# Late weight tiles' low parts, and the ranks, masks and weights of two routers, moved in a hand-ordered kernel

## The chip, the cores and the metric

The kernel runs on one core of one Trainium2 chip. The metric is device time in microseconds (us) of one execution, as the median of several. Besides it there is one execution recorded by the profiler, whose trace gives start and length of every instruction.

## What is computed

One layer of a small vision transformer, for 16 images of 3 x 96 x 96 pixels: patches of 16 x 16 are embedded (37 tokens an image with the class token, 256 features), then follow attention and a feed-forward part with a router, each behind a layer norm and with a residual.

```python
h = _L0_tok_ref(x, ...)                                  # patches, class token, positions
h = h + _L0_attn_ref(_layernorm(h), wq, wk, wv, wo)      # rotary, softmax over the 37 tokens of an image
h = h + _L0_ffn_ref(_layernorm(h), ...)
# _L0_ffn_ref, E = 8 experts, the best 2 of a token, rank R = 16, F = 1024, SCALE = 2:
probs = softmax(x @ gate_w.T);  vals, idx = top_k(probs, 2);  rw = vals / sum(vals)
d1 = einsum('enr,efr->enf', einsum('nd,erd->enr', x, A1), B1) * SCALE     # d3 with A3, B3
act = silu((x @ w_gate.T)[None] + d1) * ((x @ w_up.T)[None] + d3)
out = einsum('ne,enf->nf', weight, act) @ w_down.T
z = einsum('enf,erf->enr', act, A2)
out = out + einsum('ne,enr,edr->nd', weight, z, B2) * SCALE
```

## The kernel before

Products that have to be near fp32 are made of three passes: each operand is split into a high part (rounded to the matmul's reduced fp32 form) and a low part (what is left), and `product` issues hi x hi, hi x lo and lo x hi. So every tile of weights and every activation needs a high part, made by ScalarE (ACT) as a copy, and a low part, made by VectorE (DVE) as a subtraction. The names end in `_hi` and `_lo`.

The images are taken in two halves, h = 0 with 6 images (222 tokens) and h = 1 with 10 (370 tokens). The feed-forward part has 8 tiles of 128 features (FT = 8), so there are 16 steps n = 0 to 15, step n on half n // 8 and tile n % 8. Attention of half 1 is spread over the steps 2 to 7 of half 0. No scheduler is at work: each engine (TensorE = PE, ACT, VectorE = DVE, GpSimd = POOL, SyncE = SP) has a list of calls in the program, runs it strictly in that order, and waits on semaphores. So an instruction that waits holds up all that is behind it on its engine.

A step n is on PE: `common(n, 0)` (gate, 6 matmuls), `slot_part(n, 0, 0)` (3 matmuls, ends the gate of the best expert, slot 0), `common(n, 1)` and `slot_part(n, 0, 1)` (the same for the up projection), `slot_part(n, 1, 0)` and `slot_part(n, 1, 1)` (slot 1, the second expert, added in place into the same PSUM bank), and the products of an earlier step, `first_ranks` and `down` (1 and 3 products). Between them ACT makes `silu(n, slot)` from the gate, DVE multiplies by the up projection (`gated`, tile act_ring), POOL weighs slot 1 (`weigh_second`) and adds the two (`mix`, tile mix_ring), and ACT and DVE split the sum (`mix_hi_part`, `mix_lo_part`, tiles mixr). `slot_part(n, 1, 1)` waits for `gated(n, 0)`, `common(n + 1, 0)` waits for `silu(n, 1)` and `common(n + 1, 1)` for `gated(n, 1)`.

A router of half h runs ahead of step 8h. PE makes `router(h)` (logits) and `rank_products(h)` (the products with A1 and A3, one for w = 0 and one for w = 1). DVE makes `logits_of` and `choose` (which expert is first and second, tile chosen, then the difference of the two logits, gap). PE spreads chosen over the experts' ranks (`spread_masks`), ACT copies that to `mask`, and copies the ranks to `ranks_r_hi` and, unrounded, to `ranks`; POOL subtracts the two (`ranks_lo_part`). DVE multiplies ranks by masks, eight multiplications that make `slot_r` (`slot_inputs(h, s)`, four for each slot s), of which the slot parts of step 8h wait for two each. From gap, ACT makes a tanh and DVE the two weights of a token (`weigh`, tiles slot_w and slot_wx), PE spreads them (`spread_weights`), ACT copies them (`weight_copy`), and POOL needs them from then on.

The low parts of the eight weight tiles (`tile_lo(t)`, three chunks of 384 columns each, line 604) lie between other work of DVE; `common(t, 0)` waits for all three of tile t. At two places, ahead of `slot_part(1, 1, 0)` and of `common(7, 0)`, PE is given filler matmuls on zeros (`keep_warm`, 7 and 15, 512 columns each).

Of the kernel before, what the change touches and what calls it, by code (L numbers as in the profile page):

```python
# [19 lines left out]
P = 128  # L20
# [60 lines left out]
def vit_block(nc, front, x1, qk_w, value_w, rest_w, ffn_w, const1, const2, out):  # L81
    ctx = ExitStack()
    with ctx:
# [53 lines left out]
        ranks = sb("ranks", [P, 2, MAX_TOK])  # L137
# [73 lines left out]
        ranks_hi, ranks_raw, ranks_lo = sem("ranks_hi_ready"), sem("ranks_copied"), sem("ranks_lo_ready")  # L211
# [9 lines left out]
        down_mm, low1_mm, lowm_mm = sem("down_mm"), sem("low1_mm"), sem("lowm_mm")  # L221
# [5 lines left out]

        low = ranks
# [34 lines left out]
        def mask_bank(h, s):  # L263
            return bank[((3, 4), (2, 4))[h][s]]
# [63 lines left out]
        def _(pool):  # L328
# [65 lines left out]
            ranks_lo_part(0)  # L394
            second_mask(0)
            for n in range(NS - 1):
                if n == 2:
                    rotated_queries(1)
                elif n == 6:
                    inv_std("b1", 0, GROUPS[1])  # L400
                elif n == FT:
                    ranks_lo_part(1)
                    second_mask(1)
                weigh_second(n)
                if n == 0:
                    inv_std("a1", 0, GROUPS[1])
                mix(n)

        @block.scalar
        def _(act):  # L410
# [148 lines left out]
            xT_hi_part("a1")  # L559
            silu(2, 0)  # L560
            for g in range(GROUPS[1]):
                keep_resid(1, g)
            scale_resid(0)
            mix_hi_part(1)
            silu(2, 1)
            act_hi_part(2)
            for n in range(3, NS):
                silu(n, 0)
                if n != FT:
                    mix_hi_part(n - 1)  # L570
                silu(n, 1)
# [6 lines left out]
                elif n == FT - 1:  # L578
                    xT_hi_part("b1")
# [817 lines left out]
```

## Time and profile before

| | us |
|---|---|
| median of 3 runs (lowest, highest) | 165.67 (165.56, 166.61) |
| the profiled execution's own time | 165.28 |
| its span, first to last instruction | 163.5 |
| PE busy (share of the span) | 151.4 (93%) |
| VectorE busy | 92.5 (57%) |
| ScalarE busy | 62.0 (38%) |
| GpSimd busy | 39.5 (24%) |

The span is what the trace shows; the 1.8 us that the execution's time has above it lie around it. Matmuls are pipelined, one begins while the one ahead still runs, so a matmul's length in the trace is longer than the distance to the next, and the distance of two starts is what it costs in a dense stretch. Granted clock is the share of TensorE's full speed (2.4 GHz) that the chip allowed; 0.5 is 1.2 GHz.

### The profile page before, as it was taken

What the parts mean: (1) busy time and instruction counts of PE and PEld (TensorE: products, weight loads), DVE (VectorE), ACT (ScalarE), POOL (GpSimd) and SP (SyncE); (2) the same over time, 40 slices, a digit from 0 to 9 for tenths busy, and PEclk for the clock granted to TensorE, in tenths of its full rate; (3) what the DMA queues carried; (4) which work ended last, traced back from release to release, by engine and by line L of the source; (5) the groups of instructions that cost most, each with busy time, mean ns of one, the idle gap of its engine ahead of it and who ended that gap; (6) DMA issues with size and microseconds to landing.
All of it is one profiled execution on the core that took longest, in us unless ns stands there. A gap on an engine that the chain in (4) does not pass through costs nothing. (4 is left out here: it accounts for less than half of the span.)

```text
span 163.5 us, 2607 instructions
## 1 busy us (share of the span) xinstructions
PE 151.4 (93%) x958; PEld 131.7 (81%) x958; DVE 92.5 (57%) x237; ACT 62.0 (38%) x145; POOL 39.5 (24%) x58
## 2 busy tenths in 40 slices
PE   6999999998898999999998996799999999999972
PEld 2775966595777999988848895688999999999950
DVE  0045989879975586385795578923604423323462
ACT  3019489444366122493202333147312233233210
POOL 2011701031431533121160305104404134134000
PEclk9999999999999999999999999569999999999999
DMA  5999993000000000000000000000001000000002
GB/s 160 336 390 421 414 412 153 2 0 0 4 0 2 0 4 0 0 4 0 0 2 0 6 0 0 0 0 0 4 0 56 0 4 0 0 0 2 0 0 93
DMA packets 3884, 10.09 MB, mean 62 GB/s; under 512 B 416, under 2 KB 1952, under 8 KB 3872
## 3 DMA queue, kind: packets, MB, share of 16 engines
q1 hardware_dynamic: 3872, 9.93, 16.0%
q8 instruction: 7, 0.11, 0.3%
q14 instruction: 5, 0.04, 0.1%
HBM read 9.32 MB, written 0.61 MB: 61 GB/s over the span
## 5 line engine op out<-in xcount | busy, mean ns | idle before, releaser
L790 DVE TENSOR_TENSOR act_ring<-bank,act_ring 128x222 f32<-128x222 f32 (+1 forms) x32 | 14.9, 466 | 44.6 <-PE bank L977 43.4
L370 POOL TENSOR_TENSOR act_ring<-act_ring,weight 128x222 f32<-128x222 f32 (+1 forms) x15 | 13.7, 912 | 62.6 <-DVE act_ring L790 55.2
L506 ACT ACTIVATE act_ring<-bank 128x222 f32<-128x222 f32 (+1 forms) x32 | 13.4, 417 | 36.3 <-PE bank L977 36.0
L975 PE MATMUL bank<-slot_r_hi,ffn_hi 128*128 128x222 f32 (+1 forms) x64 | 21.3, 333 | 3.0 <-DVE slot_r_lo L779 2.6
L975 PE MATMUL bank<-xT_hi,ffn_hi 128*128 128x222 f32 (+1 forms) x64 | 20.2, 316 | 1.6 <-DVE ffn_lo L604 1.0
L977 PE MATMUL bank<-slot_r_hi,ffn_lo 128*128 128x222 f32 (+1 forms) x64 | 20.1, 314 | 0.0
L976 PE MATMUL bank<-slot_r_lo,ffn_hi 128*128 128x222 f32 (+1 forms) x64 | 20.1, 313 | 0.0
L976 PE MATMUL bank<-xT_lo,ffn_hi 128*128 128x222 f32 (+1 forms) x64 | 19.5, 304 | 0.0
L977 PE MATMUL bank<-xT_hi,ffn_lo 128*128 128x222 f32 (+1 forms) x64 | 19.4, 303 | 0.0
L975 PEld LDWEIGHTS bank<-slot_r_hi,ffn_hi 128*128 128x128 f32 x64 | 12.6, 196 | 4.8 <-DVE slot_r_lo L779 3.5
L975 PE MATMUL bank<-mixr_hi,ffn_hi 128*128 128x222 f32 (+1 forms) x48 | 14.8, 309 | 0.9 <-DVE mixr_lo L801 0.9
L604 DVE TENSOR_TENSOR ffn_lo<-ffn_raw,ffn_hi 128x384 fp32r<-128x384 f32 x24 | 15.5, 692 | 0.0
L975 PEld LDWEIGHTS bank<-xT_hi,ffn_hi 128*128 128x128 f32 x64 | 12.2, 191 | 3.0 <-issue 2.1
L976 PE MATMUL bank<-mixr_lo,ffn_hi 128*128 128x222 f32 (+1 forms) x48 | 14.6, 304 | 0.0
L977 PE MATMUL bank<-mixr_hi,ffn_lo 128*128 128x222 f32 (+1 forms) x48 | 14.5, 302 | 0.0
L514 ACT ACTIVATE actr_hi<-act_ring 128x222 fp32r<-128x222 f32 (+1 forms) x16 | 7.2, 453 | 18.5 <-PE bank L977 18.5
L977 PEld LDWEIGHTS bank<-slot_r_hi,ffn_lo 128*128 128x128 f32 x64 | 12.7, 199 | 0.0
L976 PEld LDWEIGHTS bank<-slot_r_lo,ffn_hi 128*128 128x128 f32 x64 | 12.7, 198 | 0.0
L976 PEld LDWEIGHTS bank<-xT_lo,ffn_hi 128*128 128x128 f32 x64 | 12.4, 193 | 0.0
L977 PEld LDWEIGHTS bank<-xT_hi,ffn_lo 128*128 128x128 f32 x64 | 12.2, 191 | 0.0
L378 POOL TENSOR_TENSOR mix_ring<-act_ring 128x222 f32<-128x222 f32 (+1 forms) x15 | 10.9, 729 | 2.2 <-issue 0.5
L521 ACT ACTIVATE mixr_hi<-mix_ring 128x222 fp32r<-128x222 f32 (+1 forms) x16 | 7.2, 450 | 10.0 <-POOL mix_ring L378 7.7
(164 smaller groups left out, 324.6 us busy)
## 6 DMA issues: line engine op xcount, KB each, us to landing
ffn_raw<-ffn_w SPq DMA_DIRECT2D x8, 576.0 KB, 11.6
front_sb<-front SPq DMA_DIRECT2D x6, 239.0 KB, 3.9
x_sb<-x SPq DMA_DIRECT2D x1, 555.0 KB, 7.1
valout<-value_w SPq DMA_DIRECT2D x1, 512.0 KB, 6.4
qkw_raw<-qk_w SPq DMA_DIRECT2D x2, 256.0 KB, 6.7
rest<-rest_w SPq DMA_DIRECT2D x1, 392.0 KB, 7.5
x_sb<-x SPq DMA_DIRECT2D x1, 370.0 KB, 6.4
out<-yT SPq DMA_DIRECT2D x2, 185.0 KB, 1.9
```

What stands on the lines that cost most here:

```text
L370: nc.gpsimd.tensor_tensor(at, at, weight[h][:, 1, :], ALU.mult).then_inc(act2w, 1)
L378: nc.gpsimd.tensor_tensor(mix_ring[:, n % 2, 0:size], act_ring[:, n % 2, 0, 0:size], act_ring[:, n % 2, 1, 0:size], ALU.add).then_inc(mixe ...
L506: nc.scalar.activation(act_ring[:, n % 2, slot, 0:TOK[n // FT]], up_bank(n, 0), ACT.Silu).then_inc((silu1, silu2)[slot], 1)
L514: nc.scalar.activation(actr[n % 2][0][:, 0:size], act_ring[:, n % 2, 0, 0:size], ACT.Copy).then_inc(act_hi, 1)
L521: nc.scalar.activation(mixr[n % 2][0][:, 0:size], mix_ring[:, n % 2, 0:size], ACT.Copy).then_inc(mix_hi, 1)
L604: nc.vector.tensor_tensor(ffn_lo[t][:, at], ffn_raw[t][:, at], as_f32(ffn_hi[t][:, at]), ALU.subtract).then_inc(t_lo[t], 1)
L790: nc.vector.tensor_tensor(at, up_bank(n, 1), at, ALU.mult).then_inc((act1, act2)[slot], 1)
L975: nc.tensor.matmul(dst, w[0], x[0], start=start, stop=False, skip_group_check=open_bank)
L976: nc.tensor.matmul(dst, w[0], x[1], start=False, stop=False, skip_group_check=open_bank)
L977: return nc.tensor.matmul(dst, w[1], x[0], start=False, stop=stop, skip_group_check=open_bank)
```

## The change

- `tile_lo` of the tiles 4 to 7 moves on DVE: tile 4's first two chunks from step 0 to behind the first rotation of half 1 in step 2, tile 5 into the steps 3 and 4, tile 6 into step 4 behind `top_scores(1)`, tile 7 from step 6 to the end of step 4.
- Both fillers of PE go.
- `ranks_lo_part` moves from POOL to DVE, behind the choice of the experts, and reads the ranks from PSUM; ACT's unrounded copy `ranks` goes, and the high part of w = 0 waits for its own product alone. The rest of `choose` becomes `score_gap`, behind it.
- `spread_masks` moves ahead of `common(8h, 1)` on PE; for half 0 the masks get banks 5 and 6. The eight multiplications of `slot_inputs` stand in a row in both halves. `weigh` moves behind `gated(8h, 0)`, `spread_weights` into step 1 and step 9, and so do the copies of the weights and what POOL does with them. For half 0 two `embedded_stats` move behind `gated`.
- ACT loads the table for Silu ahead of `xT_hi_part("b0")` and not between the router and `silu(0, 0)`; `scale_resid(1)` moves to step 9.
- The layer norm of half 1 (`normalise`, `keep_resid`, the transposes of "a1") is put one step later, between the parts of step 2, and needs the copies of two groups only; the transposes of "b1" move ahead of `slot_part(7, 1, 1)`, its splits ahead of `silu(7, 1)` and `gated(7, 1)`.
- `act_hi_part` waits for `first_ranks` of two steps earlier (first_mm), not for its `down`. `apart_bf` is made ahead of the rotation.

```diff
@@ vector, steps 3 to 7
             act_lo_part(3)
+            tile_lo(5, (0, 1))
             gated(4, 0)
             mix_lo_part(3)
+            tile_lo(5, (2,))
             top_scores(1)
+            tile_lo(6)
             gated(4, 1)
             act_lo_part(4)
-            tile_lo(5)
-            tile_lo(6)
+            tile_lo(7)
             gated(5, 0)
...
             act_lo_part(6)
-            tile_lo(7)
             normalise(1)
             gated(7, 0)
             mix_lo_part(6)
+            xT_lo_part("b1")
             gated(7, 1)
             act_lo_part(7)
-            xT_lo_part("b1")
             mix_lo_part(FT - 1)
             logits_of(1)
             choose(1)
-            weigh(1)
+            ranks_lo_part(1)
+            score_gap(1)
             slot_inputs(1, 0)
             slot_inputs(1, 1)
-            for n in range(FT, NS):
+            gated(FT, 0)
+            weigh(1)
+            gated(FT, 1)
+            act_lo_part(FT)
+            for n in range(FT + 1, NS):
                 gated(n, 0)
...
+            def ranks_lo_part(h):
+                for w in range(2):
+                    dve.wait_ge(ranks_hi, 2 * h + w + 1)
+                    at = slice(w * MAX_TOK, w * MAX_TOK + TOK[h])
+                    nc.vector.tensor_tensor(ranks_r[1][:, at], rank_bank(h, w), as_f32(ranks_r[0][:, at]),
+                                            ALU.subtract).then_inc(ranks_lo, 1)
@@ scalar
+            act.wait_ge(s_warm, 1)
+            nc.scalar.activation(warm[:], zeros[:, 0:1], ACT.Silu).then_inc(s_warm, 1)
             xT_hi_part("b0")
             tile_hi(7)
-            ranks_copy(0)
+            ranks_hi_part(0)
             mask_copy(0)
             gap_to_tanh(0)
-            act.wait_ge(s_warm, 1)
-            nc.scalar.activation(warm[:], zeros[:, 0:1], ACT.Silu).then_inc(s_warm, 1)
             silu(0, 0)
-            weight_copy(0)
             silu(0, 1)
             act_hi_part(0)
             silu(1, 0)
+            weight_copy(0)
+            silu(1, 1)
             normalise(1, 0)
             normalise(1, 1)
+            silu(2, 0)
+            keep_resid(1, 2)
+            keep_resid(1, 3)
+            xT_hi_part("a1")
             mix_hi_part(0)
-            silu(1, 1)
+            silu(2, 1)
             act_hi_part(1)
...
@@ tensor
             common(0, 0)
+            spread_masks(0)
             common(0, 1)
-            spread_masks(0)
             embedding_end(1, (KX - 1,), (0, 1))
             slot_part(0, 0, 0)
             slot_part(0, 0, 1)
+            slot_part(0, 1, 0)
             embedding_end(1, (KX - 1,), (2, 3))
-            slot_part(0, 1, 0)
-            spread_weights(0)
             slot_part(0, 1, 1)
             common(1, 0)
             slot_part(1, 0, 0)
+            spread_weights(0)
             common(1, 1)
             slot_part(1, 0, 1)
-            keep_warm(7, bank[6])
             slot_part(1, 1, 0)
             slot_part(1, 1, 1)
+            common(2, 0)
+            slot_part(2, 0, 0)
             transpose_rows("a1")
-            for n in range(2, FT):
-                if n == FT - 1:
-                    keep_warm(15, bank[6])
+            common(2, 1)
+            slot_part(2, 0, 1)
+            slot_part(2, 1, 0)
+            queries_keys(1, 0)
+            first_ranks(0)
+            down(0)
+            slot_part(2, 1, 1)
+            for n in range(3, FT):
...
             common(FT, 0)
+            spread_masks(1)
             common(FT, 1)
             first_ranks(FT - 1)
             down(FT - 1)
-            spread_masks(1)
-            slot_part(FT, 0, 0)
-            slot_part(FT, 0, 1)
-            spread_weights(1)
-            slot_part(FT, 1, 0)
-            slot_part(FT, 1, 1)
+            for w in range(2):
+                slot_part(FT, 0, w)
+            for w in range(2):
+                slot_part(FT, 1, w)
             for n in range(FT + 1, NS):
                 common(n, 0)
+                if n == FT + 1:
+                    spread_weights(1)
                 slot_part(n, 0, 0)
```

VectorE before, from the maxima of half 1's scores (neg_top1) to step 7: ffn5_lo, ffn6_lo and ffn7_lo are the low parts of weight tiles, the rows with act_ring<-bank7 are `gated`, xnorm_b1 is the layer norm of half 1.

```order
L679 TENSOR_REDUCE neg_top1<-bank5 37x1
L790 TENSOR_TENSOR act_ring<-bank7,act_ring 128x222
L795 TENSOR_TENSOR actr0_lo<-act_ring,actr0_hi 128x222
L604 TENSOR_TENSOR ffn5_lo<-ffn5_raw,ffn5_hi 128x384 x3
L604 TENSOR_TENSOR ffn6_lo<-ffn6_raw,ffn6_hi 128x384 x3
...
L795 TENSOR_TENSOR actr0_lo<-act_ring,actr0_hi 128x222
L604 TENSOR_TENSOR ffn7_lo<-ffn7_raw,ffn7_hi 128x384 x3
L724 TENSOR_SCALAR xnorm_b1<-resid1,moments_b1,rstd_b1 111x256 x3
```

VectorE in the change, from the end of step 3 to the end of step 4.

```order
L796 TENSOR_TENSOR actr1_lo<-act_ring,actr1_hi 128x222
L594 TENSOR_TENSOR ffn5_lo<-ffn5_raw,ffn5_hi 128x384 x2
L791 TENSOR_TENSOR act_ring<-bank7,act_ring 128x222
L802 TENSOR_TENSOR mixr1_lo<-mix_ring,mixr1_hi 128x222
L594 TENSOR_TENSOR ffn5_lo<-ffn5_raw,ffn5_hi 128x384
L664 TENSOR_REDUCE neg_top1<-bank5 111x3
L669 TENSOR_REDUCE neg_top1<-bank5 37x1
L594 TENSOR_TENSOR ffn6_lo<-ffn6_raw,ffn6_hi 128x384 x3
L791 TENSOR_TENSOR act_ring<-bank7,act_ring 128x222
L796 TENSOR_TENSOR actr0_lo<-act_ring,actr0_hi 128x222
L594 TENSOR_TENSOR ffn7_lo<-ffn7_raw,ffn7_hi 128x384 x3
```

Tile 7 now stands in step 4, ahead of the attention's sums and statistics of half 1, and no longer behind them.

VectorE before, from the choice of half 1's experts to step 8: slot_w1 and slot_wx1 are `weigh(1)`, slot_r1 are the products of ranks and masks.

```order
L754 SCALAR_TENSOR_TENSOR chosen1<-place,chosen1 111x512
L756 SCALAR_TENSOR_TENSOR second<-place,logits1 111x32
L758 TENSOR_REDUCE best<-second 111x4
L759 TENSOR_TENSOR gap1<-best 111x4
L765 TENSOR_SCALAR slot_w1<-gap_tanh1 111x4
...
L770 COPY slot_wx1<-slot_w1 111x1024
L779 TENSOR_TENSOR slot_r1_hi<-ranks_r_hi,mask1 128x370
L779 TENSOR_TENSOR slot_r1_lo<-ranks_r_lo,mask1 128x370
...
L790 TENSOR_TENSOR act_ring<-bank7,act_ring 128x370 x2
```

The same place in the change.

```order
L751 SCALAR_TENSOR_TENSOR chosen1<-place,chosen1 111x512
L730 TENSOR_TENSOR ranks_r_lo<-bank5,ranks_r_hi 128x370
L730 TENSOR_TENSOR ranks_r_lo<-bank6,ranks_r_hi 128x370
L757 SCALAR_TENSOR_TENSOR second<-place,logits1 111x32
L759 TENSOR_REDUCE best<-second 111x4
L760 TENSOR_TENSOR gap1<-best 111x4
L780 TENSOR_TENSOR slot_r1_hi<-ranks_r_hi,mask1 128x370
L780 TENSOR_TENSOR slot_r1_lo<-ranks_r_lo,mask1 128x370
...
L791 TENSOR_TENSOR act_ring<-bank7,act_ring 128x370
L766 TENSOR_SCALAR slot_w1<-gap_tanh1 111x4
```

The two ranks' low parts are new here, and the weights stand behind the eight multiplications and the first `gated` of step 8.

TensorE before, at the end of step 7's `down` and the masks of half 1 (chosen1).

```order
L975 MATMUL bank1<-mixr1_hi,ffn7_hi 128x222
L976 MATMUL bank1<-mixr1_lo,ffn7_hi 128x222
L977 MATMUL bank1<-mixr1_hi,ffn7_lo 128x222
L1142 MATMUL bank2<-ident_bf,chosen1 128x111 x3
L1142 MATMUL bank2<-ident_bf,chosen1 128x37
L1142 MATMUL bank4<-ident_bf,chosen1 128x111 x3
L1142 MATMUL bank4<-ident_bf,chosen1 128x37
L975 MATMUL bank0<-slot_r1_hi,ffn0_hi 128x370
```

TensorE in the change, at the same masks.

```order
L985 MATMUL bank0<-xT1_hi,ffn0_lo 128x370
L1148 MATMUL bank2<-ident_bf,chosen1 128x111 x3
L1148 MATMUL bank2<-ident_bf,chosen1 128x37
L1148 MATMUL bank4<-ident_bf,chosen1 128x111 x3
L1148 MATMUL bank4<-ident_bf,chosen1 128x37
L983 MATMUL bank7<-xT1_hi,ffn0_hi 128x370
L984 MATMUL bank7<-xT1_lo,ffn0_hi 128x370
```

The masks stand between the two halves of `common` of step 8, so that `common(8, 1)`, `first_ranks(7)` and `down(7)` are behind them.

## Rows read from the trace of the kernel before

**Rows 1.** The page: TensorE's busy time, and its granted clock in 40 slices.

```profile
PE 151.4 (93%) x958; PEld 131.7 (81%) x958; DVE 92.5 (57%) x237; ACT 62.0 (38%) x145; POOL 39.5 (24%) x58
PEclk9999999999999999999999999569999999999999
```

**Rows 2.** Timeline of PE, steps 0 to 2: start, length, what; idle before.

```profile
38.15 0.37 PE L975 MATMUL bank<-slot_r_hi,ffn_hi 128*128 128x222 f32 x1 [0.39 <-DVE slot_r_lo L779]
...
42.55 0.37 PE L975 MATMUL bank<-xT_hi,ffn_hi 128*128 128x222 f32 x1 [0.58 <-ACT act_ring L506]
...
44.66 1.69 PE L984 MATMUL bank<-zeros 128*128 128x512 bf16 x7
...
47.30 0.98 PE L1039 MATMUL bank<-ident_r,xnorm_a 111*128 111x111 f32 x8
...
51.23 0.41 PE L975 MATMUL bank<-xT_hi,qkw_hi 128*128 128x370 f32 x1 [0.76 <-issue]
```

**Rows 3.** Timeline of PE, the starts of steps 5 and 7.

```profile
71.62 0.34 PE L975 MATMUL bank<-xT_hi,ffn_hi 128*128 128x222 f32 x1 [0.38 <-DVE ffn_lo L604]
...
82.40 3.41 PE L984 MATMUL bank<-zeros 128*128 128x512 bf16 x15
86.41 0.34 PE L975 MATMUL bank<-xT_hi,ffn_hi 128*128 128x222 f32 x1 [0.60 <-DVE ffn_lo L604]
```

**Rows 4.** Timeline of PE, the second router: masks, slot parts, weights, step 9.

```profile
100.03 0.82 PE L1142 MATMUL bank<-ident_bf,chosen 111*128 111x111 bf16 x8
103.11 0.68 PE L975 MATMUL bank<-slot_r_hi,ffn_hi 128*128 128x370 f32 x1 [2.26 <-DVE slot_r_lo L779]
...
105.12 2.01 PE L1153 MATMUL bank<-ident_r,slot_wx 111*128 111x111 f32 x8
...
109.81 0.33 PE L975 MATMUL bank<-xT_hi,ffn_hi 128*128 128x370 f32 x1
109.98 0.34 PE L976 MATMUL bank<-xT_lo,ffn_hi 128*128 128x370 f32 x1
```

**Rows 5.** Windows: length, busy us of PE, PEld, DVE, ACT, POOL, clock, DMA.

```profile
34.87:56.25 21.38, 19.28 (x139) 16.10 (x138) 15.65 (x46) 10.19 (x31) 7.51 (x10) 1.00 0.00 1
100.85:103.11 2.26, 0.01 (x1) 0.01 (x1) 1.87 (x4) 0.85 (x2) 0.84 (x1) 0.91 0.00 0
103.11:109.07 5.96, 5.96 (x20) 4.95 (x21) 3.12 (x7) 1.16 (x3) 0.00 (x0) 0.50 0.00 0
```

**Rows 6.** Timeline of DVE: low parts of tiles, xT of half 1, the second router.

```profile
31.23 1.48 DVE L604 TENSOR_TENSOR ffn_lo<-ffn_raw,ffn_hi 128x384 fp32r<-128x384 f32 x3
...
43.13 1.87 DVE L604 TENSOR_TENSOR ffn_lo<-ffn_raw,ffn_hi 128x384 fp32r<-128x384 f32 x2
...
48.82 0.99 DVE L646 TENSOR_TENSOR xT_lo<-bank,xT_hi 128x370 fp32r<-128x370 f32 x2 [0.57 <-ACT xT_hi L443]
...
94.72 0.21 DVE L731 TENSOR_REDUCE logits<-bank 111x24 f32<-111x48 f32 x1 [0.79 <-PE bank L1118]
...
96.96 0.69 DVE L754 SCALAR_TENSOR_TENSOR chosen<-place,chosen 111x512 bf16<-111x512 f32 x1
...
101.86 1.19 DVE L779 TENSOR_TENSOR slot_r_lo<-ranks_r_lo,mask 128x370 fp32r<-128x370 f32 x1
...
105.24 0.53 DVE L779 TENSOR_TENSOR slot_r_lo<-ranks_r_lo,mask 128x370 fp32r<-128x370 f32 x1
```

**Rows 7.** Timeline of ACT (three rows) and POOL (two): table load, masks, weighing.

```profile
30.23 0.60 ACT L443 ACTIVATE xT_hi<-bank 128x222 fp32r<-128x222 f32 x2 [1.51 <-PE bank L1039]
...
36.74 1.28 ACT L548 ACT_TABLE_LOAD   x1
...
100.88 0.85 ACT L480 ACTIVATE mask<-bank 128x370 f32<-128x370 f32 x2 [1.80 <-PE bank L1142]
...
110.08 1.14 POOL L370 TENSOR_TENSOR act_ring<-act_ring,weight 128x370 f32<-128x370 f32 x1 [7.43 <-ACT weight L486]
111.36 0.84 POOL L378 TENSOR_TENSOR mix_ring<-act_ring 128x370 f32<-128x370 f32 x1
```

More of the change, by code:

```diff
@@ L136, in vit_block @@
         chosen = [sb(f"chosen{h}", [GR, 2, GROUPS[h], EXPERTS, RANK], BF16) for h in parts]
-        ranks = sb("ranks", [P, 2, MAX_TOK])
+        low = sb("low", [P, 2, MAX_TOK])
         ranks_r = pair("ranks_r", 2 * MAX_TOK)
@@ L226, in vit_block @@
         ident = as_f32(ident_r[:])
-        low = ranks
         def tok_psum(h, g):
@@ L553, in _ @@
             silu(1, 0)
+            weight_copy(0)
+            silu(1, 1)
             normalise(1, 0)
             normalise(1, 1)
+            silu(2, 0)
+            keep_resid(1, 2)
+            keep_resid(1, 3)
+            xT_hi_part("a1")
             mix_hi_part(0)
-            silu(1, 1)
+            silu(2, 1)
             act_hi_part(1)
[L559 to L562, printed above, removed]
+            keep_resid(1, 0)
+            keep_resid(1, 1)
             scale_resid(0)
+            act_hi_part(2)
             mix_hi_part(1)
-            silu(2, 1)
-            act_hi_part(2)
             for n in range(3, NS):
@@ L755, in choose, with score_gap @@
                                                op0=ALU.is_equal, op1=ALU.subtract).then_inc(chosen_ready, 1)
+            def score_gap(h):
+                groups = GROUPS[h]
+                at = place[:, 0:groups]
                 link(nc.vector.scalar_tensor_tensor(out=second[:, 0:groups], in0=at, scalar=1.0, in1=logits[h][:],
@@ L771, in weigh, with slot_inputs @@
                                       ).then_inc(slots_ready, 1)
-            def slot_inputs(h, s):
+            def slot_inputs(h, s, ways=range(2)):
                 dve.wait_ge(mask_ready, 2 * h + s + 1)
-                for w in range(2):
+                for w in ways:
                     for i, ready in enumerate((ranks_hi, ranks_lo)):
@@ L865, in _ @@
             dve.wait_ge(ld_const2, 16)
+            nc.vector.tensor_copy(apart_bf[:], cst2[:, C_OWN:C_ALL]).then_inc(s_apart, 1)
             rotate(0, 0)
@@ L868, in _ @@
             rotated_keys(0)
-            nc.vector.tensor_copy(apart_bf[:], cst2[:, C_OWN:C_ALL]).then_inc(s_apart, 1)
             tile_lo(0, (0, 1))
@@ L885, in _ @@
             choose(0)
+            ranks_lo_part(0)
+            score_gap(0)
             slot_inputs(0, 0)
+            slot_inputs(0, 1)
+            gated(0, 0)
             dve.wait_ge(s_blank, 1)
@@ L889, in _ @@
             embedded_stats(1, 1)
-            slot_inputs(0, 1)
             weigh(0)
-            gated(0, 0)
-            for g in (2, 3):
-                embedded_stats(1, g)
+            gated(0, 1)
+            embedded_stats(1, 2)
+            embedded_stats(1, 3)
             for g in range(GROUPS[1]):
@@ L897, in _ @@
             spread_of("a1", 0, GROUPS[1])
-            gated(0, 1)
             act_lo_part(0)
-            tile_lo(4, (0, 1))
+            gated(1, 0)
             shift_of(1, 0, GROUPS[1])
             normalise_embedded(2)
+            gated(1, 1)
             normalise_embedded(3)
-            gated(1, 0)
-            mix_lo_part(0)
-            gated(1, 1)
-            act_lo_part(1)
             xT_lo_part("a1")
             gated(2, 0)
+            mix_lo_part(0)
+            act_lo_part(1)
+            rotate(1, 0)
+            tile_lo(4, (0, 1))
             mix_lo_part(1)
-            rotate(1, 0)
             gated(2, 1)
```

83 lines of the change are left out of this document (34 added, 49 removed).

## Prediction

> **What bounds the kernel now.** I read first the busy shares and the clock: TensorE is busy for 93% of the span, no other engine above 57%, so the time is TensorE's matmuls plus what TensorE loses [rows 1]. The chain of work that ended last covers the last few microseconds only, so I went through TensorE's timeline and asked of each start whether it lies further from the one before than in a dense stretch, where 370 columns come every 0.17 us (109.81 to 109.98) [rows 4]. Losses lie close together in three places and nowhere else after the first 35 us.
>
> Place 1, steps 0 to 2: waits of 0.39, 0.58 and 0.76 us, and seven fillers [rows 2]. Place 2, steps 5 and 7: 0.38 us for tile 5's low part; then fifteen fillers and 0.60 us for tile 7's, together 4.01 us from 82.40 to 86.41 [rows 3]. Place 3, the second router: the masks are issued at 100.03, then TensorE stands for 2.26 us until VectorE has multiplied ranks by masks [rows 4], and its clock falls: 0.50 granted, the lower of the two levels (1.2 GHz), for the 5.96 us of the next window, after 1.00 all through the work before the wait [rows 5, 1]. A filler is no useful work: where it stands, TensorE would have waited, so that it goes is worth nothing unless what was waited for comes earlier.
>
> **Place 2, part by part.** The low parts of tile 7 stood behind the attention's statistics of half 1. They now stand at the end of step 4, where VectorE waited for TensorE. A chunk takes 0.49 us in one row and 0.93 in another [rows 6], so the six chunks of tiles 6 and 7 cost 3.0 to 5.6 us there, and even the longer figure leaves tile 7 ready more than 8 us ahead of step 7, since steps 5 and 6 lie between (71.62 to 82.40 is 10.8 us) [rows 3]. What they delay is `gated(4, 1)` and `gated(5, 0)`, for which TensorE comes only after `values(1)` and most of step 5. Next late would be `gated(6, 1)`, which `common(7, 1)` needs: VectorE has it behind the statistics as before, and my walk through the new order puts it level with TensorE's arrival. So 4.0 goes, and of tile 5's wait 0.4 with the slower first matmul behind it: **4.5 us**, bounds 3.9 and 4.6.
>
> **Place 1.** The window from the end of `common(0, 0)` to the start of step 3 is 21.38 us, with 19.28 busy, of which 1.69 is fillers [rows 5, 2]. So 2.10 idle and 1.69 fillers, 3.8 us, can go; the slower first matmul behind each wait (0.41 us at 51.23 against 0.33 at 109.81, both of 370 columns) [rows 2, 4] and the smaller gaps between kinds of work I estimate at 0.7 for the seven or so places. What comes in its place, by following VectorE's new list: `spread_masks(0)` now arrives 0.2 ahead of chosen; `slot_part(0, 1, 0)` 0.3 ahead of its multiplication; `slot_part(1, 1, 1)` 0.35 ahead of `gated(1, 0)`, which has the statistics of half 1 in front; and the queries of half 1 wait for xT. That one goes from the start of the transposes to the second xT low part, 47.30 to 49.81, 2.5 us before [rows 2, 6]; the new order has step 2's up projection and two slot parts, 2.2 us with the transposes' own 0.98, to cover it, and leaves 0.5 with ACT's two copies in front. In step 3 `gated(2, 1)` stands behind two chunks of tile 4, which cost 1.0 or 1.9: a wait of 0 or 0.45, I take 0.2. Together 1.55. The table load, 1.28 us and its dummy, leaves the path to the first Silu [rows 7]; it falls into ACT's 1.51 us idle ahead of xT's copies, which it just fits; uncovered it would cost the router up to 0.1. Ranks' low parts on VectorE instead of ACT and POOL cost two short operations there and take two copies from ACT. Earlier `apart_bf` takes 0.2 off the first scores, before this window. Net 4.5 - 1.55 + 0.2, **3.1 us**, bounds 2.0 and 4.3.
>
> **Place 3.** What can go: the 2.26 us wait, and the low clock. The 5.96 us hold twelve matmuls of 370 columns and eight transposes [rows 5]; the twelve would take 12 x 0.17 = 2.04 at the full clock, the transposes half of 1.94 (105.12 to 107.06), so 3.0 and a saving of 2.9; with the rest of the recovery 3.1. Sum 5.4.
>
> What comes. First, masks: from the start of logits to the end of chosen VectorE needs 96.96 + 0.69 - 94.72 = 2.93 us [rows 6]. TensorE has rank products and `common(8, 0)`, eighteen matmuls, 3.06 us, ahead of the masks, so it would hardly wait, if logits began at once. They stand behind `mix_lo_part(7)`, though, and that chain is now longer: xT's copy, silu(7, 1), gated, POOL's two, ACT's and VectorE's splits, some 4 us behind the transposes, while TensorE's own way there (`slot_part(7, 1, 1)`, `first_ranks`, `down`, router) is 3. So logits come about 1 us late: a wait of 1.2, between 0.1 and 1.3. Second, the slot inputs: the eight multiplications start 0.45 us apart ((105.24 - 101.86 - 1.19 + 0.53) / 6 = 0.45, the contended one set aside) [rows 6], 0.9 a slot part where TensorE needs 0.51. Ahead of them VectorE has the ranks' low parts (two of 0.5) and the gap (0.6); ACT has the masks in 0.85 [rows 7], covered by these. TensorE has `common(8, 1)`, `first_ranks(7)` and `down(7)`, 2.4 us, behind the masks: the first two slot parts find their inputs, the third waits 0.4 and the fourth 0.8, with `gated(8, 0)` in front of it. Third, the weights of half 1 come in step 9: copy, POOL's 1.14 and 0.84 [rows 7], ACT's split, and silu(9, 1) behind it: 4.2 us after the transposes, against TensorE's 3.5: 0.7. Sum 3.1, bounds 1.5 and 4.2. Net **2.3 us**, bounds 1.2 and 3.9.
>
> **Sum.** 4.5 + 3.1 + 2.3 = 9.9 us, from the profiled execution's own 165.28: **155.4 us**. That execution lies 0.4 below the median of the three runs, which I leave in the range. The bounds give 165.28 - 12.8 = 152.5 and 165.28 - 7.1 = 158.2. Steps 10 to 15 and the tail are the same work in the same order and move as they are.
>
> **Rivals.**
>
> The clock falls again at the second router. For it: the clock fell there, and of the 2.26 us wait some 1.2 + 0.4 + 0.8 are left, now as three waits with dense work between. Against it: waits of 0.39 to 0.76 us leave the clock at 1.00 in place 1, the one of 0.76 at 51.23 with the last filler 5 us behind it [rows 2, 5]. Price 3.0 us: 158.4. The Trainium skill, TensorE: Matmul & The Clock Gate, section A second HAM failure mode: psum-queue depth-cycling, says that short pauses between groups of matmuls, if frequent enough, make the clock swing between its levels; it speaks for this rival, and against giving up the fillers. By it 158.4 and more; by the trace, whose clock stays at 1.00 through place 1's short waits, 155.4. Chance 0.15.
>
> The waits come out longer, 2 to 4 us more in all, since my walk lets each wait end at once and VectorE's chains meet POOL's work: a chunk of 0.93 where I count 0.49, a multiplication of 1.19 for 0.53 [rows 6]. Chance 0.15, 157.4 to 159.5.
>
> The slots and the masks come sooner, and TensorE keeps its waits under 0.3: 151.5 to 152.5, chance 0.1.
>
> Slower than before. Mechanism: without the seven fillers the waits in steps 0 to 2 bring the clock down early, and the short waits that follow keep it at 0.50. At that level the work of the 5.96 us window takes twice its 3.0, so every microsecond of full-speed work costs 1 more; to eat up 9.9 us, ten such microseconds have to run at the low level, thus steps 1 and 2 and more; down to the router it would be 50 us more. Against it: 0.39, 0.58 and 0.76 us within 13 us did not move the clock before [rows 2, 5]. Chance 0.03, from 166 up. That the change does nothing (each wait only changes its name) would need 9.9 us of new waits, or low parts that are again behind what they were behind; the order shows tile 7 elsewhere. Chance 0.02.
>
> **How the numbers follow.** Forecast (152.5 to 157.4) 0.55, the rivals 0.15, 0.15, 0.1, 0.03 and 0.02. The range leaves out the slower half of the longer waits, half of the sooner ones, and the last two: 152.0 to 158.7. One per cent, 1.7 us, is about what a measurement of this kernel can tell from no change: faster 0.95, same 0.02, slower 0.03.
>
> **What the new profile would show.** A span near 153.6; no fillers after the first eight; no wait of a `common` for a tile's low part; step 7 starting some 7 to 8 us earlier than 86.41, step 3 some 3 earlier than 56.25; at the second router waits of TensorE for chosen (about 1), for slot_r and for act_ring, each under 1.3, and a granted clock of 1.00 there in place of 0.50; in step 9 a wait of about 0.7 for ACT's silu. I am wrong if the clock dips at the router or in steps 0 to 2, if `common(7, 1)` waits for `gated(6, 1)` by more than half a microsecond, or if logits start more than 1.5 us after the router's last matmul.

## The result, and the profile after

The changed kernel takes 155.44 us (median of 4, 155.06 to 155.68), the kernel before 165.62 beside it (163.83 to 166.61): ratio 0.9474, 95% interval 0.9422 to 0.9527. The forecast was 155.4 us with a range of 152.0 to 158.7. The profiled executions are 155.06 (span 153.3) against 165.28 (163.5). Executions of one kernel differ in whether and where TensorE's clock falls, so the mean granted clock stands beside a time below where that matters.

The page of the changed kernel answers to [rows 1]: TensorE's busy share is the same 93% of a shorter span, 22 instructions fewer, which are the fillers, and no slice under 9 in the clock.

```profile
PE 142.6 (93%) x936; PEld 126.2 (82%) x936; DVE 91.7 (60%) x241; ACT 61.1 (40%) x141; POOL 35.9 (23%) x54
PEclk9999999999999999999999999999999999999999
```

TensorE's timeline of the changed kernel (start, length, what; idle before) answers to [rows 2 to 4]: the last product of half 0's values, steps 0 to 3, the start of step 7, then the second router to step 10.

```profile
19.90 0.28 PE L985 MATMUL bank<-vo_hi,xT_lo 128*111 128x256 f32 x1
...
37.86 0.34 PE L983 MATMUL bank<-slot_r_hi,ffn_hi 128*128 128x222 f32 x1 [0.20 <-ACT act_ring L492]
...
43.48 0.37 PE L983 MATMUL bank<-slot_r_hi,ffn_hi 128*128 128x222 f32 x1 [0.22 <-DVE act_ring L791]
...
47.76 0.41 PE L983 MATMUL bank<-xT_hi,qkw_hi 128*128 128x370 f32 x1 [0.22 <-issue]
...
54.23 0.37 PE L983 MATMUL bank<-xT_hi,ffn_hi 128*128 128x222 f32 x1 [0.63 <-DVE act_ring L791]
...
78.85 0.27 PE L983 MATMUL bank<-xT_hi,ffn_hi 128*128 128x222 f32 x1
...
90.70 0.82 PE L1148 MATMUL bank<-ident_bf,chosen 111*128 111x111 bf16 x8 [0.82 <-DVE chosen L751]
...
95.24 0.41 PE L983 MATMUL bank<-slot_r_hi,ffn_hi 128*128 128x370 f32 x1 [0.15 <-ACT act_ring L492]
...
96.39 0.41 PE L983 MATMUL bank<-slot_r_hi,ffn_hi 128*128 128x370 f32 x1 [0.40 <-DVE act_ring L791]
...
98.00 1.25 PE L1159 MATMUL bank<-ident_r,slot_wx 111*128 111x111 f32 x8
...
103.52 0.44 PE L983 MATMUL bank<-xT_hi,ffn_hi 128*128 128x370 f32 x1 [0.56 <-ACT act_ring L492]
```

Step 7 starts without a wait, 7.56 us earlier than the 86.41 of [rows 3]. The weights' transposes take 1.25 us where they took 2.01 [rows 4]. Four waits of 0.15 to 0.82 us stand where one of 2.26 stood [rows 4]; a fifth, of 0.21 at 102.19, stood in step 9 before as well. One new wait, at 54.23, is larger than any forecast for step 3. The windows (length, busy us of PE, PEld, DVE, ACT, POOL, clock, DMA) answer to [rows 5]: the first went from 21.38 to 18.04 us, and behind the start of the masks the clock is 1.00, where it was 0.50 behind the 2.26 us wait.

```profile
34.39:52.43 18.04, 17.38 (x132) 15.32 (x131) 14.60 (x47) 8.78 (x26) 5.29 (x8) 1.00 0.01 1
...
90.70:96.98 6.28, 5.73 (x38) 4.93 (x39) 6.10 (x19) 2.30 (x6) 0.00 (x0) 1.00 0.00 0
96.98:103.52 6.54, 5.77 (x33) 4.77 (x32) 2.37 (x5) 2.15 (x6) 2.62 (x3) 1.00 0.00 1
```

VectorE's timeline of the changed kernel answers to [rows 6]: around the wait at 54.23, tile 7's low parts, and the second router.

```profile
50.98 1.81 DVE L594 TENSOR_TENSOR ffn_lo<-ffn_raw,ffn_hi 128x384 fp32r<-128x384 f32 x2
52.72 1.16 DVE L802 TENSOR_TENSOR mixr_lo<-mix_ring,mixr_hi 128x222 fp32r<-128x222 f32 x1
53.80 0.38 DVE L791 TENSOR_TENSOR act_ring<-bank,act_ring 128x222 f32<-128x222 f32 x1
...
66.20 2.34 DVE L594 TENSOR_TENSOR ffn_lo<-ffn_raw,ffn_hi 128x384 fp32r<-128x384 f32 x3
...
87.41 0.39 DVE L802 TENSOR_TENSOR mixr_lo<-mix_ring,mixr_hi 128x222 fp32r<-128x222 f32 x1 [1.74 <-ACT mixr_hi L507]
87.71 0.20 DVE L721 TENSOR_REDUCE logits<-bank 111x24 f32<-111x48 f32 x1
...
89.95 0.69 DVE L751 SCALAR_TENSOR_TENSOR chosen<-place,chosen 111x512 bf16<-111x512 f32 x1
```

Tile 7's low parts end at 68.5, over 10 us ahead of step 7. The router's logits start right behind `mixr_lo`, which waited 1.74 us for ACT.

Where the time came from is best read from starts: the first matmul of step n in TensorE's timeline, one kernel beside the other. "Front" is the time to the last product of half 0's values, the row at 19.90 above. All columns are one profiled execution each, in us; the labels are those of the experiments below.

| stretch | before | after | e3 | e4 | e5 | e10 | e8 |
|---|---|---|---|---|---|---|---|
| front | 20.46 | 19.90 | 20.27 | 20.09 | 20.83 | 20.15 | 19.79 |
| to step 0 | 13.74 | 13.82 | 13.76 | 13.72 | 13.75 | 13.72 | 13.58 |
| steps 0 to 3 | 28.11 | 25.65 | 25.67 | 28.11 | 25.64 | 28.12 | 24.77 |
| steps 4 to 6 | 24.10 | 19.48 | 24.09 | 19.94 | 19.47 | 19.93 | 19.65 |
| step 7, router's products | 10.25 | 9.85 | 12.35 | 10.80 | 9.86 | 9.86 | 9.85 |
| steps 8 to 10 | 26.23 | 23.99 | 23.97 | 26.24 | 26.33 | 25.27 | 22.44 |
| step 11 to the end | 40.61 | 40.61 | 40.59 | 40.60 | 40.62 | 40.55 | 40.62 |

The change gained 2.46 us in place 1, 4.62 in place 2, 0.40 in step 7 and 2.24 in place 3, 9.72 together. The other 0.48 of the 10.20 between the two spans is the front (0.56, less 0.08 lost up to step 0). No part of the change explains it: with the front of before untouched it ended at 20.46, 19.93, 19.80, 20.09 and 20.15 in five traces, and with that of the change at 19.79 to 20.83 in seven.

### The profile page after: what moved, and what is told of

The parts are those of the page before. It is cut to its first block and busy times, and to the rows that moved or that the text cites. A ratio compares the mean times of both kernels' runs of the same rounds, so it can differ in the third digit from the quotient of the medians.

```text
span 153.3 us, 2557 instructions
## 1 busy us (share of the span) xinstructions
PE 142.6 (93%) x936; PEld 126.2 (82%) x936; DVE 91.7 (60%) x241; ACT 61.1 (40%) x141; POOL 35.9 (23%) x54
## 5 line engine op out<-in xcount | busy, mean ns | idle before, releaser
L358 POOL TENSOR_TENSOR act_ring<-act_ring,weight 128x222 f32<-128x222 f32 (+1 forms) x15 | 13.2, 883 | 56.8 <-DVE act_ring L791 43.4
L983 PE MATMUL bank<-slot_r_hi,ffn_hi 128*128 128x222 f32 (+1 forms) x64 | 20.5, 320 | 1.2 <-DVE act_ring L791 0.8
L984 PE MATMUL bank<-slot_r_lo,ffn_hi 128*128 128x222 f32 (+1 forms) x64 | 19.4, 303 | 0.0
L985 PE MATMUL bank<-slot_r_hi,ffn_lo 128*128 128x222 f32 (+1 forms) x64 | 19.4, 303 | 0.0
L983 PEld LDWEIGHTS bank<-slot_r_hi,ffn_hi 128*128 128x128 f32 x64 | 12.1, 190 | 3.0 <-DVE slot_r_lo L780 1.1
L985 PEld LDWEIGHTS bank<-slot_r_hi,ffn_lo 128*128 128x128 f32 x64 | 12.2, 190 | 0.0
L984 PEld LDWEIGHTS bank<-slot_r_lo,ffn_hi 128*128 128x128 f32 x64 | 12.1, 190 | 0.0
L802 DVE TENSOR_TENSOR mixr_lo<-mix_ring,mixr_hi 128x222 fp32r<-128x222 f32 (+1 forms) x16 | 8.1, 509 | 3.8 <-ACT mixr_hi L507 3.8
```

The source lines that it names most:

```text
L358: nc.gpsimd.tensor_tensor(at, at, weight[h][:, 1, :], ALU.mult).then_inc(act2w, 1)
L802: nc.vector.tensor_tensor(mixr[n % 2][1][:, 0:size], mix_ring[:, n % 2, 0:size], as_f32(mixr[n % 2][0][:, 0:size]), ALU.subtract).then_inc ...
L983: nc.tensor.matmul(dst, w[0], x[0], start=start, stop=False, skip_group_check=open_bank)
L984: nc.tensor.matmul(dst, w[0], x[1], start=False, stop=False, skip_group_check=open_bank)
L985: return nc.tensor.matmul(dst, w[1], x[0], start=False, stop=stop, skip_group_check=open_bank)
```

## The experiments

**Fillers left out of the kernel before (e1).**

```
-            keep_warm(7, bank[6])
...
-                if n == FT - 1:
-                    keep_warm(15, bank[6])
```

> The kernel before with its seven and its fifteen fillers taken out and nothing else changed. If the fillers only kept the clock up, taking them out alone gains nothing: the waits for the layer norm in step 1 and for tile 7 stay, each ends when it did, and without fillers the clock may fall in the wait of about 4.0 us ahead of step 7, since one of 2.26 us was enough at the second router. Then the time is 165.6 to 169. If instead the fillers themselves were part of the loss, the time falls by up to 1.5 us, to 164.

Measured: 168.15 us, ratio to before 1.0181 (1.0119 to 1.0243), mean clock 0.95 to 0.96 against 0.98 of most executions of before. TensorE's timeline, then the windows:

```profile
46.38 0.37 PE L975 MATMUL bank<-slot_r_hi,ffn_hi 128*128 128x222 f32 x1 [1.71 <-DVE act_ring L790]
...
88.11 0.41 PE L975 MATMUL bank<-xT_hi,ffn_hi 128*128 128x222 f32 x1 [3.85 <-DVE ffn_lo L604]
```

```profile
50.00:54.00 4.00, 4.00 (x18) 3.91 (x17) 0.78 (x2) 2.50 (x8) 0.00 (x0) 0.50 0.00 0
...
88.11:92.00 3.89, 3.89 (x20) 3.89 (x21) 1.14 (x4) 0.63 (x2) 0.00 (x0) 0.56 0.00 0
```

The waits are as long as fillers and rest were together, and each is followed by a low clock. So the fillers hid no work, but they were worth 2.65 us (168.15 less the 165.5 of before beside it) as long as the waits were there. In the profiled pair steps 0 to 3 lose 2.19 and step 7 1.62, while steps 8 to 10, where the clock fell in both, take 0.88 less.

**Fillers at the second router of the kernel before (e2).**

```
             spread_masks(1)
+            keep_warm(10, bank[6])
```

> The kernel before with ten fillers more, ahead of the first slot part of step 8, into PSUM bank 6, inside the wait of 2.26 us at the second router. The ten take about 2.1 us there, so the wait is not longer, and only the clock can move. If the low clock costs 3.1 us there, as the prediction has it, the granted clock stays at 1.00 and the time falls by about 3 to 162.5. If the low clock is mostly hidden behind VectorE's multiplications of ranks and masks, the time stays within 1 us of 165.6.

Measured: 163.63 us, ratio 0.9894 (0.9853 to 0.9935), 1.000 or 0.997 in nine of ten executions. TensorE's timeline, then the window:

```profile
101.80 2.33 PE L984 MATMUL bank<-zeros 128*128 128x512 bf16 x10
...
105.65 1.24 PE L1153 MATMUL bank<-ident_r,slot_wx 111*128 111x111 f32 x8
```

```profile
104.13:108.17 4.04, 3.88 (x21) 2.80 (x20) 3.12 (x7) 1.01 (x3) 0.00 (x0) 1.00 0.00 0
```

The fillers fill the 2.26 us wait [rows 4] and delay nothing: the first slot part starts 6.45 us behind step 8 in both kernels. From the first slot part to step 9 it is 4.04 us, against 5.96 [rows 5]: the low clock there cost 1.9 to 2.0 us (steps 8 to 10 take 24.21 here), not the 3.1 of the forecast. At the full clock the second slot part starts 0.46 us behind the matmul ahead of it (104.57 to 105.03), not 0.17: it waits for VectorE's multiplications, one per 0.45 us, and part of the gain is lost to that.

The trace is that of the tenth execution, 164.57 us at 0.989. Its clock fell at another place, behind the router's products of 8 and 16 columns, with no wait above 0.59 us in the 8 us before. Step 7 and the router's products take 11.78 us there, 1.5 more than before. TensorE's timeline, then the window:

```profile
92.72 0.23 PE L1117 MATMUL bank<-gate,xT_hi 128*111 128x16 f32 x1 [0.23 <-issue]
```

```profile
94.00:96.00 2.00, 2.00 (x12) 2.00 (x11) 1.66 (x7) 0.00 (x0) 0.00 (x0) 0.51 0.00 0
```

So a long wait is not the only thing that the clock has fallen behind here. It was back at 1.00 in step 8, so the reading of the fillers stands.

**Place 2 undone (e3) and alone (e4).** e3 is the changed kernel with the low parts of tiles 5 to 7 back, without fillers; e4 the kernel before with those low parts moved and the fifteen fillers left out. Only lines added are shown.

```
 e3:         act_lo_part(4)          e4:         act_lo_part(3)
+            tile_lo(5)              +            tile_lo(5, (0, 1))
+            tile_lo(6)                           gated(4, 0)
             gated(5, 0)                          ...
...                                  +            tile_lo(6)
             act_lo_part(6)                       gated(4, 1)
+            tile_lo(7)                           act_lo_part(4)
             normalise(1)            +            tile_lo(7)
```

> The changed kernel with the low parts of tiles 5, 6 and 7 put back where they were (5 and 6 behind act_lo_part(4), 7 behind act_lo_part(6)), still without fillers. If place 2 of the prediction is worth 4.5 us by itself, the time rises by 4.5 to 160, and by up to 3 more if the clock falls in the wait, which no filler covers now. If the low parts only moved a wait from one place to another, it stays within 1 us of 155.4.

> The kernel before with the low parts of tiles 5, 6 and 7 placed as in the change and the fifteen fillers taken out; the other places stay. If place 2 is worth 4.5 us and independent of the others, the time falls by 4.5 to 161. If VectorE's added work in steps 3 and 4 delays what TensorE waits for (gated, the scores), 1 to 2 us less.

Measured: e3 162.55 us, 7.1 above the changed kernel; e4 161.66, ratio to before 0.9790 (0.9731 to 0.9849), 3.8 below the 165.5 of before beside it. TensorE's wait for tile 7 in e3 with the window behind it, and what e4 waits for instead:

```profile
83.79 0.53 PE L982 MATMUL bank<-xT_hi,ffn_hi 128*128 128x222 f32 x1 [3.84 <-DVE ffn_lo L594]
```

```profile
83.79:90.00 6.21, 6.21 (x34) 6.21 (x35) 1.83 (x6) 0.64 (x2) 0.00 (x0) 0.59 0.00 0
```

```profile
73.70 0.37 PE L976 MATMUL bank<-slot_r_hi,ffn_hi 128*128 128x222 f32 x1 [0.39 <-ACT act_ring L506]
...
86.07 0.37 PE L976 MATMUL bank<-slot_r_hi,ffn_hi 128*128 128x222 f32 x1 [0.34 <-DVE act_ring L790]
```

In e4 steps 4 to 6 win 4.16 us, and step 7 gives 0.55 back, with a wait ahead of `slot_part(7, 1, 1)` for `gated(7, 0)`, which VectorE has behind the layer norm of half 1. VectorE's timeline, e4 and then the changed kernel, whose TensorE has the transposes of "b1" in that place:

```profile
83.61 2.10 DVE L724 TENSOR_SCALAR xnorm_b<-resid,moments_b,rstd_b 111x256 f32<-111x256 f32 x4 [0.58 <-POOL rstd_b L332]
85.64 0.37 DVE L790 TENSOR_TENSOR act_ring<-bank,act_ring 128x222 f32<-128x222 f32 x1
```

```profile
82.62 0.38 DVE L791 TENSOR_TENSOR act_ring<-bank,act_ring 128x222 f32<-128x222 f32 x1
```

In the changed kernel the gate ends at 83.00, while TensorE transposes (82.55 to 83.46), and no wait is left; e10, which has that edit too, takes 9.86 there. In e3 4.6 us come back as wait and 2.5 more as low clock in step 7, as in e1.

**The second router's old order in the changed kernel (e5), and with fillers (e9).** e9 adds the two lines marked below to e5. In both, `weigh` on VectorE and two copies on ACT go back as well, which is not shown.

```
             common(FT, 0)
-            spread_masks(1)
             common(FT, 1)
             first_ranks(FT - 1)
             down(FT - 1)
+            spread_masks(1)
+            pe.wait_ge(ranks_lo, 2 * HALVES)     (e9)
+            keep_warm(7, bank[6])                (e9)
             for w in range(2):
                 slot_part(FT, 0, w)
+            spread_weights(1)
             for w in range(2):
                 slot_part(FT, 1, w)
             for n in range(FT + 1, NS):
                 common(n, 0)
-                if n == FT + 1:
-                    spread_weights(1)
```

> The changed kernel with the second router's order of before: the masks' matmuls behind down of tile 7, the weights' transposes between step 8's slot parts, the weights' arithmetic on DVE ahead of the slot inputs, and the two copies on ACT that belong to it. Theory: the third place is what its positions in the two traces say, 2.4 us (10.31 ahead at step 10, 7.95 ahead at the rank products), so this takes 157.8 us (157.2 to 158.6), with a wait of PE of some 2 us in front of the first slot part, the granted clock near 0.5 behind it, and no wait for chosen. Rival: the gain there comes from the ranks' low parts on DVE and the copy that was left out on ACT, which stay changed here, and the order is worth under 0.8 us: 155.4 to 156.2, and no fall of the clock.

> The changed kernel with the second router's order of before, as in the experiment on that order, and seven fillers of 128x512 zeros on PE behind the masks' matmuls. With that order alone 3 of 5 executions took 155.0 to 155.2 us at a mean clock of 0.997 to 1.000, and 2 took 158.0 to 158.3 at 0.978. Theory: the order itself is worth nothing to 0.3 us, and all that it brings is that PE's wait of 1.77 us is cut up and its clock doesn't fall behind it; with the fillers in the wait every execution is at 0.997 or more and takes 154.9 to 155.6 us, as the changed kernel does. Rival: the fast executions owed their time to something else, and the fillers (1.6 us in a wait of 1.8) only delay the first slot part: 155.8 to 157 us.

Measured, e5: 154.95, 154.97 and 155.23 us at a mean clock of 0.997 to 1.000, and 157.96 and 158.26 at 0.978. The profile is of one of the two at 0.978. TensorE's timeline, then the window behind the wait:

```profile
95.51 0.44 PE L982 MATMUL bank<-slot_r_hi,ffn_hi 128*128 128x370 f32 x1 [1.77 <-DVE slot_r_lo L779]
```

```profile
95.51:101.25 5.74, 5.61 (x21) 4.41 (x21) 3.12 (x7) 1.17 (x3) 0.00 (x0) 0.60 0.00 0
```

Measured, e9: 154.85 us (154.58 to 155.85), all six at 0.999 or 1.000. TensorE's timeline (six of the seven fillers have a record):

```profile
93.16 1.46 PE L991 MATMUL bank<-zeros 128*128 128x512 bf16 x6 [0.16 <-issue]
94.78 0.44 PE L982 MATMUL bank<-slot_r_hi,ffn_hi 128*128 128x370 f32 x1 [0.16 <-DVE slot_r_lo L779]
```

Both theories of e5 were half right. At the full clock the order of before is as fast as the new one, if not a little faster (steps 8 to 10 take 23.72 in e9, 23.99 in the changed kernel; the intervals of the two ratios overlap, 0.9404 with 0.9353 to 0.9455 for e9). What the order buys, by these runs, is that no wait is long enough to bring the clock down with it: the executions of the changed kernel and of e6 to e8, 22 in all, are at 0.997 or more. e10 below, which has the new order but a wait of 1.77 us at the masks, is at 1.000 in three executions and at 0.985 to 0.989 in three. The kernel before has the same split: 163.03 and 163.41 us at 1.000 and 0.996, 165 at the usual 0.979.

**Steps 0 to 2 as before, all else changed (e10).** It is e4 with the edits of step 7 and of the second router; the ranks' low parts stay on POOL, as before.

```
+                if n == FT - 1:
+                    transpose_rows("b1")      ahead of slot_part(n, 1, 1)
             common(FT, 0)
+            spread_masks(1)
             common(FT, 1)
...
                 common(n, 0)
+                if n == FT + 1:
+                    spread_weights(1)
```

> The kernel before with tiles 5 to 7 placed as in the change, the last rows' transposes and low parts earlier as in the change, and the second router in the change's order, but steps 0 to 2 as they were, the seven fillers among them. Theory: the first place is worth what the positions of PE say, 2.4 us (41.85 to 39.47 us from the values' last product to step 4), and the three places add up: 157.8 us (157.2 to 158.4), at full clock. Rival: part of what the first place won is waited for later, since steps 3 to 7 depend on DVE as well: 156.0 to 156.9; or the ranks' low parts on POOL and the copies of the ranks on ACT, which stay as before here, cost at the router too: 158.5 to 159.5.

Measured: 159.69 us (159.43 to 159.47 at a clock of 1.000, 159.90 to 160.11 at 0.985 to 0.989), 4.25 above the changed kernel. The theory's 2.4 is there, in steps 0 to 3 (28.12 against 25.65); most of the rest is the second rival. Steps 8 to 10 take 1.28 more. VectorE's timeline, POOL's, and TensorE's at the masks:

```profile
93.34 1.33 DVE L756 SCALAR_TENSOR_TENSOR chosen<-place,chosen 111x512 bf16<-111x512 f32 x1
94.60 0.95 DVE L758 SCALAR_TENSOR_TENSOR second<-place,logits 111x32 f32<-111x32 f32 x1
```

```profile
92.97 2.54 POOL L358 TENSOR_TENSOR ranks_r_lo<-ranks,ranks_r_hi 128x370 fp32r<-128x370 f32 x2 [2.68 <-ACT ranks L471]
```

```profile
94.73 0.82 PE L1147 MATMUL bank<-ident_bf,chosen 111*128 111x111 bf16 x8 [1.77 <-DVE chosen L756]
```

Beside POOL's 2.54 us `chosen` takes 1.33 where the changed kernel has 0.69, and `second` 0.95 where it has 0.18. The wait at the masks is 1.77 us for 0.82. By these rows the ranks' low parts on VectorE, a line of the diff to which the forecast gave no price, are worth about 1 us at the router in the new order. They were not moved alone, and in e10 POOL's sum of the two masks, which the change also moved, lies beside a multiplication of 1.19 us (96.56). The remaining 0.45 is a wait for ACT in step 5, as in e4 at 73.70; why place 1's order removes it was not tried.

**Three waits mended (e6, e7, e8).** e6 puts logits and choice ahead of tile 7's mix on VectorE; e7 puts tile 4's first chunks behind step 2's gate, and on ACT silu(9, 1), on VectorE `gated(9, 1)`, ahead of tile 8's mix (not shown below); e8 has all three.

```
 e6                              e7
+            logits_of(1)       -            tile_lo(4, (0, 1))
+            choose(1)                       mix_lo_part(1)
             mix_lo_part(FT-1)               gated(2, 1)
-            logits_of(1)                    act_lo_part(2)
-            choose(1)          -            tile_lo(4, (2,))
                                +            tile_lo(4)
```

> The changed kernel with DVE's logits and choice of the second router ahead of the mix of tile 7. Theory: the masks' matmuls waited 0.82 us because the logits, whose products end at 86.7, started at 87.71 behind this mix, which waits for POOL and ACT; ahead of it they start 0.9 earlier, the wait falls to 0 to 0.2 and the run to 154.5 us (ratio to the changed kernel 0.993 to 0.996). Rival: the mix is then late for down of tile 7, or the slot inputs behind it end later, and the time that is won at the masks is waited at step 8's slot parts: 155.2 to 155.7 us.

> The changed kernel with tile 4's first two chunks on DVE behind gate and low part of step 2, and on ACT step 9's second silu ahead of tile 8's mix. Theory: the waits of 0.63 us at step 3's second common part and of 0.56 us at step 10's first, 0.80 and 0.72 from start to start, go, and nothing else is late: 154.0 us (153.8 to 154.6). Rival: tile 4's three chunks in a row beside POOL's rotations then hold up step 3's gate or the wait turns up at tile 4's first use, and the mix of tile 8 is late for step 10's down: 155.0 to 155.7.

> The changed kernel with the edits of both others together. Theory: the three waits lie one behind the other on PE's path and add up, 0.9, 0.7 and 0.7 us: 153.1 us (152.7 to 154.0), faster than both kernels. Rival: the path is bound elsewhere over some of these stretches, and the sum is under half of it: 154.4 to 155.4.

Measured: e6 154.56 us, e7 153.74, e8 152.69, with ratios to before of 0.9419 (0.9366 to 0.9472), 0.9363 (0.9306 to 0.9421) and 0.9306 (0.9253 to 0.9358). The interval of e8 lies below that of the changed kernel's 0.9474: 2.75 us less, faster than both kernels. That of e6 overlaps it; its gain shows in steps 8 to 10, 23.25 us for 23.99. In e6 the masks follow without a wait:

```profile
89.58 0.33 PE L985 MATMUL bank<-xT_hi,ffn_lo 128*128 128x370 f32 x1
89.78 0.82 PE L1148 MATMUL bank<-ident_bf,chosen 111*128 111x111 bf16 x8
```

In e7, VectorE's split of the mix takes 0.39 us where it took 1.16, and the gate waits for TensorE, not TensorE for it. VectorE's timeline, then POOL's:

```profile
52.03 0.39 DVE L804 TENSOR_TENSOR mixr_lo<-mix_ring,mixr_hi 128x222 fp32r<-128x222 f32 x1
53.63 0.39 DVE L793 TENSOR_TENSOR act_ring<-bank,act_ring 128x222 f32<-128x222 f32 x1 [1.21 <-PE bank L989]
```

```profile
52.07 1.19 POOL L346 TENSOR_TENSOR rot<-rot,rot 128x370 f32<-128x370 f32 x1 [4.31 <-DVE rot L653]
53.22 0.98 POOL L347 TENSOR_TENSOR rot<-rot,rot 128x370 f32<-128x370 f32 x1
```

The three waits lay one behind the other on TensorE's path: 0.88 and 1.70 us of gain make 2.58 of the 2.75.

## Why the prediction came true, point by point

**Place 2: 4.5 forecast, 4.62 measured, and 0.40 in step 7.** Step 7 no longer waits, tile 7 is ready 10 us ahead, and `common(7, 1)` does not wait for `gated(6, 1)`. `gated(6, 1)` is level with TensorE, as forecast, in e4 too: it ends at 82.74, and `common(7, 1)` starts at 82.87. Alone the edit is worth 3.6 (e4), because of a wait that the forecast did not look for, that of `slot_part(7, 1, 1)` for `gated(7, 0)`; the earlier transposes cover it. The 0.40 of step 7 stands in no term of the forecast.

**Place 1: 3.1 forecast, 2.46 measured.** Up to step 3 it went better, 3.34 (21.38 less 18.04), with waits of 0.20, 0.22 and 0.22 where 0.3, 0.35 and 0.5 were forecast. Two terms were mis-sized. `apart_bf` ahead of the rotations was to give 0.2 and gave nothing: from the values' last product to the scores' first matmul it is 0.69 us after (19.90 to 20.59), 0.58 before (20.46 to 21.04). TensorE's timeline, before and after, has the wait for the cast replaced by one for the rotation:

```profile
21.04 0.26 PE L1082 MATMUL bank<-apart_bf 128*111 128x111 bf16 x1 [0.30 <-DVE apart_bf L869]
```

```profile
20.59 0.23 PE L1089 MATMUL bank<-apart_bf 128*111 128x111 bf16 x1 [0.42 <-DVE rot L659]
```

And `gated(2, 1)` behind tile 4's two chunks was to cost 0.2, 0.45 at most; step 3 lost 0.88 there (6.94 us from its start to step 4's, 6.06 before). The walk counted slow chunks but not the split of the mix behind them, which met POOL's second rotation (52.34 to 53.63) and took 1.16. e7 took the wait away and won 0.84 in these steps.

**Place 3: 2.3 forecast, 2.24 measured, from terms that missed in opposite directions.** The new waits were 0.97 for chosen, 0.31 and 0.56 at the slot parts and 0.72 for silu(9, 1), from start to start less a pitch of 0.17 us: 2.56 against a forecast of 1.2, 0.4, 0.8 and 0.7, 3.1. The low clock was worth 2.0 (e2) and not 3.1: the forecast counted 0.9 us of multiplications a slot part in the new order, but let the old order run at 0.51 a slot part once its clock is back. By e5 and e9 the order for its own sake gains nothing: 2.26 us of one wait became 2.56 of four, and all but 0.22 of the 2.24 is the clock (24.21 of e2 less 23.99). One of the four sizes came near by luck: the third slot part was to wait for its multiplication, which ends at 94.88 as TensorE arrives, and waits for silu(8, 0) until 95.10. `slot_part(n, 1, 0)` adds into the bank that this Silu reads, and the forecast's walk has no such wait. The same holds at 37.86 for silu(0, 0). The cause of the wait for chosen, logits behind the long mix chain, was as forecast, and e6 took it away.

**The rivals.** The clock did not fall again: 1.00 in every window of the changed kernel above, through waits of 0.82, 0.15, 0.40 and 0.56 us between 90 and 104 us. That speaks, for the waits of this kernel, against the swing of the clock that the Trainium skill (TensorE: Matmul & The Clock Gate, section A second HAM failure mode: psum-queue depth-cycling) lays to pauses between groups of matmuls; the fall itself, with one wait of 1.7 to 3.9 us, is what e1, e3 and e5 show. The trace of e2 speaks the other way: there the clock fell behind small products with no wait above 0.59 us in the 8 us before. The changed kernel has the same products (85.28 to 86.59) and kept its clock in all executions; what decides it is not shown. The rival that is slower than before had a clock falling early for want of the seven fillers: e1 shows it, 0.50 from 50 to 54 us, where the wait stays. In the changed kernel the wait is gone with the fillers.

**The sum.** 9.9 forecast, 9.72 by places: place 1's missing 0.64 is mostly made up by step 7's unforecast 0.40 and 0.12 in place 2, which was luck. The profiled pair shows 10.20, since its two fronts differ by half a microsecond, which was luck too.

## What to carry to other kernels

A long wait of TensorE costs twice, once as itself and once as low clock behind it; cutting it into short ones can pay even if their sum is no smaller, and fillers in the same place did as well here. Give up fillers only together with their wait. When a low part or a split is moved on VectorE, look at what POOL runs at that moment, and charge the operations behind it too, not the moved one alone.

## What the runs showed of the hardware that was not expected

One and the same program can keep its clock through a wait in one execution and lose it in the next: e5, with a wait of 1.77 us in its trace, at 155.0 to 155.2 us three times and at 158.0 to 158.3 twice. And it can lose it with no long wait, behind products of 8 and 16 columns (e2, the execution of 164.57 us). Beside POOL an operation of VectorE can take two to five times as long: 0.39 to 1.16 us for a split of 222 columns, 0.69 to 1.33 and 0.18 to 0.95 at the choice in e10; the cast of `apart_bf` went from 0.27 to 0.79 us at its new place, beside POOL's split of `a`. In most rows it is the later of the two that pays: in e7 the split starts 0.04 us ahead of POOL's rotation and keeps its 0.39, and the rotation takes 1.19 where the next one takes 0.98; in the changed kernel it starts 0.38 behind a rotation and takes 1.16. Not in all: in the changed kernel the second part of xnorm_b starts at 81.26, 0.06 us ahead of POOL's `mix` at 81.32, and still takes 0.79 where the third takes 0.40. And operations of VectorE that read a PSUM bank kept their time beside POOL: the eight of half 0's rotation, which start 0.29 us apart, take 0.37 to 0.38 us each in the changed kernel while POOL splits `a` and rotates. VectorE's timeline:

```profile
17.27 2.45 DVE L651 TENSOR_TENSOR rot<-bank,cst 128x222 f32<-128x222 f32 x8
```
